# x in four transfers on two queues, two of its first tiles normalised by ScalarE, both powers in a row, one more block of h as f16 parts

## What was changed

x comes in four transfers of two tiles each, parts 0 and 2 on the queue of SyncE and parts 1 and 3 on that of ScalarE, where they stand ahead of the first block of wk. DVE waits for each part and makes its statistics; of the first four tiles it normalises two, and ScalarE the other two, as scale times x plus a bias (x_left, made by DVE). On POOL the second power comes before the low parts of the first weights. In the tail, block (0,2) of h is split into f16 parts like (0,0) and (0,1), and its products come after those of block (1,0).

```diff
--- before.py
+++ after.py
@@ -122,6 +122,7 @@
 FFN_WEIGHTS = {("st", 7, 4): 0, ("st", 9, 4): 1, ("st", 11, 4): 2}
 
 FIRST_WEIGHTS = [1, 0, 2]
+X_BY_DVE = 2
 FURTHER_FROM = {1: 3, 0: 3, 2: 4}
 
 WARM_UP = 21
@@ -301,6 +302,7 @@
         oT_lo = sb("oT_lo", [P, 2, ROWS], F16)
 
         bst = sb("bst", [P, 8, 4, 6], F32)
+        x_left = sb("x_left", [P, 4 - X_BY_DVE], F32)
         mv = sb("mv", [P, 8, 4, 2], F32)
         veps = sb("veps", [P, 8, 4], F32)
         rstd = sb("rstd", [P, 8, 4], F32)
@@ -352,7 +354,7 @@
             return bank[:, at:at + (i1 - i0) * WIDE].rearrange("p (i c) -> p i c", c=WIDE)
 
 
-        x_in = [sem("x_in0"), sem("x_in1")]
+        x_in = [sem(f"x_in{n}") for n in range(4)]
         w_first_in = [sem(f"w_first_in{w}") for w in range(3)]
         w_second_in = [sem(f"w_second_in{w}") for w in range(3)]
         w_third_in = [sem(f"w_third_in{w}") for w in range(3)]
@@ -372,6 +374,7 @@
         w_first_hi, w_first_lo, w_scaled, w_out_scaled, w_hi_done, w_lo_done, w_out_hi, w_out_lo, f_cast, xv_made = (
             sem(n) for n in ("w_first_hi", "w_first_lo", "w_scaled", "w_out_scaled", "w_hi_done", "w_lo_done", "w_out_hi", "w_out_lo",
                              "f_cast", "xv_made"))
+        x_left_made, xn_by_act = sem("x_left_made"), sem("xn_by_act")
         stats_done, aggr_done, veps_done, rstd_done = (
             [sem(f"{n}{i}") for i in range(8)] for n in ("stats_done", "aggr_done", "veps_done", "rstd_done"))
         dve_normed, pool_normed = (sem(n) for n in ("dve_normed", "pool_normed"))
@@ -473,6 +476,10 @@
         def m_dst(h, cols):
             return qs[(h // 2) % K_BUFS][h % 2][HEAD:HEAD + 1, 3, cols]
 
+        def x_part(x, part):
+
+            return x[:, 2 * part:2 * part + 2, :].rearrange("p t d -> p (t d)")
+
         def first_weights(parts, twice, w):
 
             return parts[:, w, 0, :] if w == 2 else twice[:, w, :, :].rearrange("p h (n e) -> p h n e", n=2)
@@ -491,9 +498,8 @@
         @block.sync
         def _(sp):
 
-            for g in range(2):
-                sp.dma_start(x_sb[:, g * 4:(g + 1) * 4, :].rearrange("p t d -> p (t d)"), xk[:, g * CH:(g + 1) * CH]
-                             ).then_inc(x_in[g], 16)
+            for part in (0, 2):
+                sp.dma_start(x_part(x_sb, part), xk[:, part * 2 * P:(part + 1) * 2 * P]).then_inc(x_in[part], 16)
             sp.dma_start(ident[:, :], ident_in).then_inc(const_in, 16)
             for w in FIRST_WEIGHTS[1:]:
                 sp.dma_start(w_raw[:, w, 0, :], (wq, wk, wv)[w][:, 0:P]).then_inc(w_first_in[w], 16)
@@ -634,7 +640,10 @@
                     if u == 0:
                         pe.wait_ge(const_in, 16)
                     for c in range(4):
-                        pe.wait_ge(xn_done, u * 4 + c + 1)
+                        if u or c < X_BY_DVE:
+                            pe.wait_ge(xn_done, u * X_BY_DVE + c + 1)
+                        else:
+                            pe.wait_ge(xn_by_act, c - X_BY_DVE + 1)
                         for _ in range(WARM_BETWEEN.get((u, c), 0)):
                             mm(s_ps[:, 0, 0:2 * P], zeros[:, 0:P], zeros[:, 0:2 * P], start=True, stop=True)
                         last = transposes(bank[:, c * P:(c + 1) * P], [xn[:, u * 4 + c, :]])
@@ -894,16 +903,19 @@
                     mm(z_tok(0)[c], h_hi[:, 0, hb, c * P:(c + 1) * P], fT[:, 2, hb * P:(hb + 1) * P], start=(hb == 0), stop=False)
                 pe.wait_ge(h_lo_by_pool, hb + 1)
                 for c in range(2):
-                    mm(z_tok(0)[c], h_lo[:, 0, hb, c * P:(c + 1) * P], fT[:, 2, hb * P:(hb + 1) * P], start=False, stop=False)
-
-            def down_whole(m, hb):
-
-                pe.wait_ge(h_done, m * HB + hb + 1)
+                    last = mm(z_tok(0)[c], h_lo[:, 0, hb, c * P:(c + 1) * P], fT[:, 2, hb * P:(hb + 1) * P],
+                              start=False, stop=(hb == HB - 1))
+                if hb == HB - 1:
+                    last.then_inc(z_ready, 1)
+
+            def down_whole(hb):
+
+                pe.wait_ge(h_done, HB + hb + 1)
                 pe.wait_ge(f_whole_made, 1)
                 for c in range(2):
-                    last = mm(z_tok(m)[c], h_f[:, m, hb, c * P:(c + 1) * P], f_whole[:, hb * P:(hb + 1) * P],
+                    last = mm(z_tok(1)[c], h_f[:, 1, hb, c * P:(c + 1) * P], f_whole[:, hb * P:(hb + 1) * P],
                               start=(hb == 0), stop=(hb == HB - 1))
-                    if hb == HB - 1 and (m == 1 or c == 1):
+                    if hb == HB - 1:
                         last.then_inc(z_ready, 1)
 
             def keep_warm(n):
@@ -924,13 +936,15 @@
             gate_up(1, 2)
             down_parts(0)
             down_parts(1)
-            down_whole(0, 2)
-            down_whole(1, 0)
-            down_whole(1, 1)
-            down_whole(1, 2)
+            down_whole(0)
+            down_parts(2)
+            down_whole(1)
+            down_whole(2)
 
         @block.scalar
         def _(act):
+            for part in (1, 3):
+                act.dma_start(x_part(x_sb, part), xk[:, part * 2 * P:(part + 1) * 2 * P]).then_inc(x_in[part], 16)
             act.dma_start(w_raw[:, FIRST_WEIGHTS[0], 0, :], wk[:, 0:P]).then_inc(w_first_in[FIRST_WEIGHTS[0]], 16)
 
 
@@ -984,6 +998,11 @@
                     act.wait_ge(pv_done, (h - 1) * BLOCKS)
                 nc.scalar.activation(slot_part(p_hi, h, j), scored, ACT.Exp).then_inc(exp_done, 1)
 
+            act.wait_ge(x_left_made, 1)
+            for c in range(X_BY_DVE, 4):
+                nc.scalar.activation(xn[:, c, :], x_sb[:, c, :], ACT.Identity,
+                                     bias=x_left[:, c - X_BY_DVE:c - X_BY_DVE + 1], scale=rstd[:, 0, c:c + 1]
+                                     ).then_inc(xn_by_act, 1)
             for item in ITEMS:
                 if item[0] == "misc":
                     misc(*item[1:])
@@ -1038,6 +1057,7 @@
             silu(0, 2)
             h_high(0, 1)
             silu(1, 0)
+            h_high(0, 2)
             silu(1, 1)
             silu(1, 2)
             x1_whole(0)
@@ -1051,11 +1071,6 @@
         def _(dve):
             tt, ts, stt = nc.vector.tensor_tensor, nc.vector.tensor_scalar, nc.vector.scalar_tensor_tensor
 
-            def stats(ln, srcs):
-                for c, s in enumerate(srcs):
-                    last = nc.vector.bn_stats(bst[:, ln, c, :], s)
-                last.then_inc(stats_done[ln], 1)
-
             def moments(ln, n):
 
                 dve.wait_ge(stats_done[ln], 1)
@@ -1080,12 +1095,18 @@
 
 
             for g in range(2):
-                dve.wait_ge(x_in[g], 16)
-                stats(g, [x_sb[:, t, :] for t in range(g * 4, (g + 1) * 4)])
+                for part in (2 * g, 2 * g + 1):
+                    dve.wait_ge(x_in[part], 16)
+                    for t in (2 * part, 2 * part + 1):
+                        last = nc.vector.bn_stats(bst[:, g, t % 4, :], x_sb[:, t, :])
+                last.then_inc(stats_done[g], 1)
                 variance(g, 4, EPS)
             for g in range(2):
                 dve.wait_ge(rstd_done[g], 1)
-                for c in range(4):
+                if g == 0:
+                    stt(out=x_left[:, :], in0=mv[:, 0, X_BY_DVE:4, 0], scalar=-1.0, in1=rstd[:, 0, X_BY_DVE:4],
+                        op0=ALU.mult, op1=ALU.mult).then_inc(x_left_made, 1)
+                for c in range(4 if g else X_BY_DVE):
                     ts(xn[:, g * 4 + c, :], x_sb[:, g * 4 + c, :], mv[:, g, c, 0:1], rstd[:, g, c:c + 1], ALU.subtract,
                        ALU.mult).then_inc(xn_done, 1)
 
@@ -1355,10 +1376,10 @@
             scale_first(1)
             pool.wait_ge(const_made, 1)
             make_rstd(0, 4)
+            make_rstd(1, 4)
             low_first(1)
-            make_rstd(1, 4)
             scale_first(0)
-            pool.wait_ge(xn_done, TILES)
+            pool.wait_ge(xn_done, 4 + X_BY_DVE)
             low_first(0)
             scale_first(2)
 
@@ -1443,6 +1464,7 @@
             make_rstd(5, 2)
             h_low(0)
             h_low(1)
+            h_low(2)
             make_rstd(6, 2)
             make_rstd(7, 2)
```

## The computation

```python
def attn(x, wq, wk, wv, wo):
    q, k, v = (jnp.einsum('bsd,hed->bhse', x, w) for w in (wq, wk, wv))
    scores = jnp.einsum('bhse,bhte->bhst', q, k) / 8
    scores = jnp.where(causal_mask, -1e9, scores)
    heads = jnp.einsum('bhst,bhte->bhse', jax.nn.softmax(scores), v)
    return heads.transpose(0, 2, 1, 3).reshape(b, s, 1024) @ wo.T

def ffn(x, w_gate, w_up, w_down):              # weights are integers / 127
    h = jax.nn.silu(x @ wg.T) * (x @ wu.T)
    return h @ wd.T

x = x + layernorm(attn(layernorm(x)))
x = x + layernorm(ffn(layernorm(x)))
```

## Where the time went without the edit

| | |
|---|---|
| time, median of 3 runs | 154.05 us (153.87 to 154.16) |
| profiled execution, its own time | 153.82 us |
| span of the slowest core (3) in it | 152.0 us (cores: 150.5 to 152.0) |
| granted TensorE clock, by core | 0.991 to 1.0 of full speed |
| PE busy | 142.2 us (94%) |
| DVE busy | 128.1 us (84%) |
| ACT busy | 121.3 us (80%) |
| POOL busy | 114.2 us (75%) |
| DMA x_sb<-xk, 2 transfers of 256 KB | 4.1 us median to landing |

### One profiled run, no edit

The page is one execution under the profiler, slowest core; times in us unless marked ns, Lnnn a source line. Parts: engine busy times, 40 slices in busy tenths (PEclk is TensorE's granted clock), DMA queues, the critical chain, the costliest instruction groups (busy, mean ns, idle before and its releaser), DMA issues.

```text
span 152.0 us, 5295 instructions; the slowest of 8 cores (150.5 to 152.0 us)
## 1 busy us (share of the span) xinstructions
PE 142.2 (94%) x1969; PEld 106.4 (70%) x1969; DVE 128.1 (84%) x335; ACT 121.3 (80%) x262; POOL 114.2 (75%) x158
## 2 busy tenths in 40 slices
PE   6999898899799999999999999999999999999970
PEld 2353466487668886888688868977897788974660
DVE  2788999998879897989898989898899867779783
ACT  3158889888789997998899799979997999850671
POOL 0568999899769999999899999967798873005332
PEclk9999999999999999999999999999999999999996
DMA  5889867599966871884097028604930000000001
GB/s 129 182 171 188 197 149 176 137 204 244 190 132 141 197 169 37 182 182 91 18 215 158 2 54 188 146 0 91 215 87 2 4 4 0 4 0 0 4 0 69
DMA packets 12857, 16.56 MB, mean 109 GB/s; under 512 B 1760, under 2 KB 8416, under 8 KB 12832
## 3 DMA queue, kind: packets, MB, share of 16 engines
q1 hardware_dynamic: 12688, 16.16, 48.3%
q10 hardware_dynamic: 144, 0.07, 0.2%
HBM read 5.60 MB, written 0.26 MB: 39 GB/s over the span
## 4 chain that ended last, share of the span: by engine, by line
PE 68%; DVE 8%; ACT 8%; DMA 7%; issue 4%; POOL 2%; SPq 1%; POOLq 1%; DVEq 0%; ACTq 0%
PE st_ps L742 8%; PE st_ps L744 6%; PE s_ps L714 6%; PE o_ps L778 5%; PE o_ps L774 5%; PE o_ps L775 5%; PE s_ps L716 4%; DMA qs_all<-q_hi 4%; PE o_ps L912 4%; DMA x_sb<-xk 3%; ACT p_f L982 3%; PE misc_ps L598 3%; PE misc_ps L614 3%; PE misc_ps L612 3%; PE misc_ps L611 3%
## 5 line engine op out<-in xcount | busy, mean ns | idle before, releaser
L1382 POOL TENSOR_TENSOR p_lo<-p_f,p_hi 128x448 f16<-128x448 f32 (+1 forms) x73 | 76.2, 1066 | 10.1 <-ACT p_hi L985 9.8
L1138 DVE TENSOR_REDUCE part_max<-s_ps 128x1 f32<-128x512 f32 (+1 forms) x80 | 53.9, 684 | 2.0 <-PE s_ps L714 0.8
L982 ACT ACTIVATE p_f<-st_ps 128x448 f32<-128x448 f32 (+1 forms) x80 | 46.5, 582 | 8.3 <-PE st_ps L745 7.9
L985 ACT ACTIVATE p_hi<-st_ps 128x448 f16<-128x448 f32 (+1 forms) x80 | 46.8, 585 | 0.0
L742 PE MATMUL st_ps<-qs_all,ks_all 128*128 128x512 f16 (+7 forms) x128 | 32.9, 285 | 0.6 <-ACT p_hi L985 0.2
L775 PE MATMUL o_ps<-v_ext,p_hi 128*128 128x64 f16 x300 | 33.0, 193 | 0.0
L774 PE MATMUL o_ps<-v_ext,p_hi 128*128 128x65 f16 x300 | 32.9, 192 | 0.0
L778 PE MATMUL o_ps<-v_ext,p_lo 128*128 128x65 f16 x300 | 29.9, 194 | 0.0
L744 PE MATMUL st_ps<-qs_all,ks_all 65*128 65x448 f16 (+6 forms) x112 | 29.1, 274 | 0.0
L774 PEld LDWEIGHTS o_ps<-v_ext,p_hi 128*128 128x128 f16 x300 | 27.8, 98 | 1.7
L775 PEld LDWEIGHTS o_ps<-v_ext,p_hi 128*128 128x128 f16 x300 | 26.1, 97 | 2.2
(11 more groups left out here) (218 smaller groups left out, 317.6 us busy)
## 6 DMA issues: line engine op xcount, KB each, us to landing
ks_all<-k_hi SPq DMA_DIRECT2D x14, 256.0 KB, 3.3
qs_all<-q_hi SPq DMA_DIRECT2D x14, 192.0 KB, 3.3
ks_all<-k_lo SPq DMA_DIRECT2D x14, 128.0 KB, 3.2
qs_all<-aux_q SPq DMA_DIRECT2D x3, 384.0 KB, 6.2
qs_all<-q_hi SPq DMA_DIRECT2D x14, 64.0 KB, 2.9
qs_all<-q_lo SPq DMA_DIRECT2D x14, 64.0 KB, 2.9
ks_all<-aux_k SPq DMA_DIRECT2D x3, 256.0 KB, 8.9
x_sb<-xk SPq DMA_DIRECT2D x2, 256.0 KB, 4.1
```

The source lines that it names most:

```text
L982: nc.scalar.activation(p_f[:, j, 0:SLOT_WIDTH[j]], scored, ACT.Exp)
L985: nc.scalar.activation(slot_part(p_hi, h, j), scored, ACT.Exp).then_inc(exp_done, 1)
L1138: nc.vector.tensor_reduce(part_max[:, h % 2, cols], s_ps[:, n % 2, 0:len(parts) * keys].rearrange("p (i k) -> p i k", k=keys), AX_X, ALU.m ...
L1382: gp.tensor_tensor(slot_part(p_lo, h, j), p_f[:, j, 0:SLOT_WIDTH[j]], slot_part(p_hi, h, j), ALU.subtract).then_inc(lo_done["pool"], 1)
```

## Forecast, written ahead of the run

The prediction took the start to be bound by the chain from x's transfer over statistics, POOL's powers and normalised tiles to the first transposes. It summed -0.48 + 0.05 us, nine tenths surviving: -0.4 us, so 153.65 us, range 153.0 to 154.4.

## Timing with the edit

The edit cost 1.3% of the run time.

| | before | changed |
|---|---|---|
| time, median | 153.87 us (153.16 to 154.16, 5 runs) | 156.41 us (154.88 to 157.41, 5 runs) |
| ratio to before | | 1.0132, 95% interval 1.0085 to 1.0179 |
| profiled execution, its own time | 153.82 us | 156.46 us |
| spans of its cores | 150.5 to 152.0 us | 150.5 to 151.5 us on seven cores, 154.7 us on core 5 |

Executions in which a whole die ran slower (near 171 us) are left out of every ratio and count here, and the ratios also leave out those over 1.5% above the fastest of their kernel, as the 157.41 us here, while the medians hold all.

A forecast was written before the change was run, and what follows sets the result against it.

The forecast's parts named there:

- there is room until about 6 us: Start, POOL: wk behind two parts of x, its scaling then at 4.37 us, could slip to about 6 us without delaying powers.
- the other side: Start: wk lands after 6.5 us, both powers slip 0.5 us or more, tail +0.1 us: 154.6 us; slower by over 0.2%: 0.15.
- 0.48 us gained as the second half of x lands earlier: Start, DVE: four transfers on two queues remove its idle wait for the second half of x, -0.48 us and no more.
- the halved work on the first tiles: Start: ScalarE takes two tiles, freeing DVE before the second power ends; shortens no step through the second half, counted as nothing.
- the order of the powers: Start, POOL: second power before the weights' low parts, where POOL sat idle 0.24 us before it; counted as nothing.
- 0 to +0.1 us for the tail: Tail: TensorE saves about 0.3 us, but first sums end some 0.2 us later and DVE's second statistics follow; 0 to +0.1 us.

## Afterwards

### Why the prediction was wrong

The prediction was 153.65 us, 0.4 us faster; measured were 156.41 us, a ratio of 1.0132.

**The main cause.** The first block of wk, which had ScalarE's queue to itself, now stands there behind two parts of x, and POOL, which works through its list in order, scales wk before it takes the two powers that the whole layer norm waits for. In the profiled execution this scaling moved from 4.05 to 5.13 us to 5.92 to 6.79 us on seven cores and to 8.80 us on one. On that core the powers came at 9.07 us although the statistics were ready by 6.60 us; the first transpose slipped to 10.68 us (the others: 8.67 us at the latest), and TensorE, idle for 3.44 us, went on at a granted clock of 0.50 (1.2 GHz) from about 11 to 14 us. From the first transpose to the high part of the second half's transposed rows it needed 3.59 us, where five other cores of the same execution needed 2.35 to 2.37 us. Later start, 2.0 us, and lower clock, 1.2 us, together make the 3.2 us by which this core's 154.7 us stand above the next, 151.5 us; and the slowest core is the time. That this link is enough for a loss of this size was shown with wk issued so late that it landed at 7.4 us or later on every core: 1.0166 (1.0088 to 1.0244), all cores of the profiled execution at 151.9 to 154.0 us. With the same late wk and both powers taken first it was 0.9987 (0.9957 to 1.0018).

**Step: "there is room until about 6 us" for wk, so its place behind x was put at nothing.** This is the step that failed. The prediction named the right transfer and the right engine, and left out the estimate of when wk would land, though the traces of the kernel before had what it needed: the second transfer of x on a queue landed up to 5.5 us after its issue. wk, third on its queue, landed 4.2 to 5.1 us after an issue that was itself 0.9 us later; once it took 7.1 us. The room was used up on most cores in the ordinary case already, though there the second power still ended no later than before (8.19 to 9.05 us against 8.27 to 9.33).

**Step: the other side, "both powers slip by 0.5 us or more", 154.6 us.** The mechanism was right, the size was not. On the late core the first power came at 9.07 us, 2.5 us behind the latest of the kernel before (6.53 us), and the clock added its own part. A wait that depends on the slowest of eight cores was priced from one core's rows.

**Step: 0.48 us gained as the second half of x lands earlier.** This step failed as well. The 0.48 us were one core's. Of the eight cores before only two had DVE waiting for the second half (0.48 and 1.38 us); on six the profile shows no gap. And the second half did not come earlier: its statistics ended at 6.08 to 7.58 us before and at 6.05 to 7.10 us after, and on four of the changed kernel's cores DVE waited for it again, 0.30 to 1.22 us. The kernel before with only the loading of x changed took 1.0032 (1.0006 to 1.0058) on one chip and 1.0013 (0.9991 to 1.0035) on another: 0.5 and 0.2 us lost, the second not clear of noise, where 0.48 us were to be gained. The Trainium skill says in "DMA: Bandwidth & Descriptors", section "Issuing engines are not separate DMA queues", that transfers started on several engines run on the same 16 DMA engines and interleave, so that only issue time is saved. These traces agree: all of x was issued by 1.6 us either way, and what one queue gained the other lost. With wk put ahead of x on ScalarE's queue, wk was scaled at 3.34 to 4.26 us but the last part of x landed as late as 7.89 us, and the kernel took 1.0101.

**Step: nothing counted for the halved work on the first tiles and the order of the powers, and 0 to +0.1 us for the tail.** Too high. With x and wk loaded as before and everything else changed the kernel took 0.9977 (0.9961 to 0.9993), a gain of 0.35 us. Which of these edits gave it was not taken apart. The tail came out 0.1 us shorter on the cores compared: the first statistics of z began 0.2 us later as forecast, but the second did not move. They had begun 1.11 us after the first, not right behind them, and now begin 0.89 us after them.

**What stays open.** The changed kernel, run again later, took 0.9995 with no core above 152.8 us in 12 executions, while in each of the five executions behind the first result there was such a core (153.1 to 155.6 us). So the steady cost of the change is small, and the 1.3% come from single late cores; of the 154.05 us from which the forecast started, 0.9995 is 154.0 us, inside the range given. The first measurement's chip is not on record, so chip and chance are not told apart. On the one late core that was profiled, the transfers behind x landed 6.6 to 7.2 us after their issue (ident, the identity matrix for the transposes, and the blocks of the weights alike, on both queues); that the other four had the same cause is inferred, and two of them kept a mean clock of 1.00. Why transfers land so late in some executions is not settled. Nor is whether the split over two queues makes it more frequent: the kernel before had a core above 152.8 us in 2 of 71 executions, the changed kernel with all of x on SyncE's queue in 1 of 9.

The other order of POOL's work does not make the kernel proof against such a core. With x on two queues and both powers first, one of ten executions had a core with the same late landings (wk after 7.3 us, ident after 7.0 us). Its transposes began at 8.67 us and the clock stayed at 1.00, but it took 153.2 us, 1.5 us above the next: its transposed rows came 0.6 us late, and TensorE waited another 1.7 us for a late copy of q rows. With the late wk and both powers first, too, one of ten executions had a core of 154.4 us, which was not profiled. Shown is what wk's late landing costs in this order of POOL's work, and that another order is free of that part.

### What to carry to other kernels

Before a transfer is put on a queue, ask what stands behind it there, and which engine waits for that in front of more urgent work: an engine that runs its list in order turns a late side input into a late main chain. Put work whose inputs come surely ahead of work that waits for a transfer; here two moved lines made a landing of wk at 8 to 9 us cost nothing that shows (0.9987 against 1.0166), though not the lateness of other transfers. Read a gap on all cores before counting it as a gain, and price a transfer by its latest landing on any core, as the slowest core is the time. Where single late cores make the time, run both kernels again before a small difference is taken for the kernel's own.

### What the runs showed of the hardware

- A transfer of 64 KB, issued at 1.64 us as third on its queue, landed after 4.2 to 5.1 us on seven cores and after 7.1 us on the eighth of the same execution; ident, wq and wv, on the other queue, took 6.6 to 7.1 us there against 3.6 to 5.3 us.
- The granted clock after a pause of TensorE is not told by the length of the pause alone: it stayed at 1.00 after 2.45, 2.11 and 1.81 us, and fell to 0.50 after 1.68, 1.98, 2.31, 2.47 and 3.44 us. Where it fell, it did so 0.1 to 2 us after the work had begun again, and stayed down for about 3.4 us. The Trainium skill, "TensorE: Matmul & The Clock Gate", "Part 1: The HAM clock gate", states that the clock has two levels, 1.2 and 2.4 GHz. The rows agree: 0.50 and 1.00, and values between only in slices in which it changed.
- A copy of q rows, issued at 16.3 to 17.4 us, landed after 2.3 to 2.5 us on six cores and after 5.3 and 5.7 us on the other two of the same execution, where TensorE waited 1.3 and 1.7 us for it.
